# Attention layer of a two-layer language-model tower: query and key operands by spreading matmuls, and new orders on all engines

### What is the reference?

```python
h = jnp.take(L0_tok_embed_matrix, x, axis=0)            # (8, 256, 128)
qkv = _layernorm(h) @ qkv_w.T + qkv_b                   # 8 heads of 16
q, k, v = split(qkv.reshape(b, s, 8, 3, 16))
scores = jnp.einsum('bshc,bthc->bhst', q, k) * 16 ** -0.5
attn = softmax(scores)
h = h + jnp.einsum('bhst,bthc->bshc', attn, v).reshape(b, s, 128) @ out_w.T + out_b
logits = _layernorm(h) @ Wr + br                        # 8 experts, the best 2 of each token
# each token's row goes to a slot of its two experts (at most 640 rows per expert),
# then the experts, their weighted sum, the second attention and the second mixture of experts
```

### What does the change do?

- Queries and keys are projected once each in fp32 by head (`project`). ScalarE adds the bias and rounds to the high part (`high`), VectorE makes the low part (`low`).
- Matrices of ones and zeros (`spread`) then copy these rows to their places in the operands, by fp32r matmuls that add the high copies and the low copy in PSUM (`operands` on TensorE); ScalarE evicts two head groups at a time (`operands` on ScalarE).
- The value bias is multiplied by the output weights once, ahead of all rounds, and added to the output bias; ScalarE copies the values.
- ScalarE, not VectorE, copies the two turned inputs `xT` and `xsT` out of PSUM. VectorE, not GpSimd, makes the one-hot choices, in one instruction for four.
- Every engine has a new order and new lags; the weighting of values is split in four groups (`weigh`), each behind its own exponentials. Small matmuls move to other PSUM banks (bank 2 for turns, contexts, outputs; bank 1 for values, maxima, logits).
- GpSimd no longer waits for the end of a round's sends; VectorE waits for them, two rounds later, ahead of writing the same buffer. Waits on the first rounds are left out, and each group of steps has its own semaphore.

```diff
-        w_rep = sb("w_rep", [P, 2, G0, P])
         one = sb("one", [1, 1])
         first_use = sb("first_use", [1, 1])
-        bias_qk = sb("bias_qk", [P, 2, G0])
-        bias_lo = sb("bias_lo", [P, 2, G0])
+        bias_qk = sb("bias_qk", [P, 2])
         wo = sb("wo", [P, D])
-        bv_bc = sb("bv_bc", [P, D])
+        bv = sb("bv", [P, 1])
+        bv_cols = sb("bv_cols", [P, P])
...
-        hi_t = sb0("hi_t", [P, 2 * G0, L], F32R)
+        qk_hi = sb0("qk_hi", [P, 2, L], F32R)
+        qk_lo = sb0("qk_lo", [P, 2, L], F32R)
+        spread = sb0("spread", [P, 2, 2, H0, 4, C0], F32R)
...
+            for x, part, row in ((0, 0, 0), (0, 0, 1), (0, 1, 2), (1, 0, 0), (1, 0, 2), (1, 1, 1)):
+                dve.tensor_copy(spread[:, x, part, :, row], ident[:].rearrange("p (h c) -> p h c", h=H0))\
+                   .then_inc(dve_const, 1)
             dve.wait_ge(ld_w0, N_W0)
-            for x in range(2):
-                rows = w_rep[:, x].rearrange("p g (q r) -> p (g q) r", q=2)
-                for r in range(3):
-                    dve.tensor_copy(rows[:, :, 16 * r:16 * r + 16], wqkv[:, x]).then_inc(dve_const, 1)
-            for x in range(2):
-                dve.tensor_scalar(bias_lo[:, x], bias_qk[:, x], lo_rows[:, x:x + 1], None, ALU.mult)\
-                   .then_inc(dve_const, 1)
-
-        DVE_CONSTS = 25
+            dve.tensor_copy(bv_cols[:], bv[:].broadcast_to([P, P])).then_inc(dve_const, 1)
+
+            dve.wait_ge(bo_turned, 1)
+            dve.tensor_tensor(bo_bc[:], ps[:, 7, 0:D], bo_bc[:], ALU.add).then_inc(dve_const, 1)
...
+            pe.matmul(ps[:, 7, 0:D], bv_cols[:], wo[:], start=True, stop=True).then_inc(bo_turned, 1)
...
-            def sent(b, p, u):
-                scattered(pool, p, u, PF_POOL, scattered1)
-
-            skewed(pool, [(norm_route, 3), (residual, 1), (gather, 0), (send, 4), (norm_keys, 0), (rows_of, 3),
-                          (sent, 4)], B)
+                scatter(pool, b, p, FINISH1, xe1, E * CAP, scattered1)
+
+            skewed(pool, [(chosen_of, 5), (gather, 0), (rows_of, 5), (rstd_rows, 4), (residual, 1), (rstd_keys, 1),
+                          (send, 5)], B)
...
+            def low(b, p, u):
+
+                dve.wait_ge(*HIGH.at(b, "k"))
+                for x, name in enumerate("qk"):
+                    dve.scalar_tensor_tensor(qk_lo[:, x], ps[:, 0, x * L:(x + 1) * L], bias_qk[:, x:x + 1],
+                                             qk_hi[:, x].bitcast(F32), ALU.add, ALU.subtract)\
+                       .then_inc(*LOW.step(name))
...
-            skewed(dve, [(turned, 1), (finish, 4), (residual, 3), (rows_norm, 3), (keys, 1), (rows_turned, 3),
-                         (stats_keys, 0), (pick, 3), (queries, 1), (values, 1), (norm_keys, 0),
-                         (maxima((0,)), 1), (contexts, 2), (maxima((1,)), 1), (placed, 3), (maxima((2, 3)), 1),
-                         (less_parts, 1)], B)
+            skewed(dve, [(less_parts, 2), (low, 1), (placed, 4), (residual, 3), (finish, 4), (stats_keys, 0),
+                         (rows_norm, 3), (norm_keys, 0), (maxima(0), 1), (maxima(1), 1), (pick, 3), (maxima(2), 1),
+                         (contexts, 2), (maxima(3), 1)], B, peeled=2)
...
+            def high(b, p, u):
+                act.wait_ge(*QK_PE.at(b, "done"))
+                after(act, SPREAD[1], b - 1)
+                for x, name in enumerate("qk"):
+                    act.activation(qk_hi[:, x], ps[:, 0, x * L:(x + 1) * L], ACT.Identity,
+                                   bias=bias_qk[:, x:x + 1]).then_inc(*HIGH.step(name))
...
+            def operands(n):
+                dst, bank, g = ((k_op, 2, 0), (k_op, 0, 2), (q_op, 0, 0), (q_op, 1, 2))[n]
+
...
+                    act.activation(dst[:, p, g:g + 2].rearrange("p g t -> p (g t)"), ps[:, bank], ACT.Identity)\
+                       .then_inc(*OPS[n].step("done"))
...
-            skewed(act, [(high("k", 1, range(G0)), 1), (maxima, 2), (exps(range(G0)), 2),
-                         (high("q", 0, range(G0)), 1), (sums, 2), (weights, 3), (contexts, 2)], B)
+                       .then_inc(*WEIGHTS1.step(f"top{s}"))
+
+            skewed(act, [(high, 1), (contexts, 3), (values, 1), (maxima, 2), (operands(2), 1), (exps(0), 2),
+                         (exps(1), 2), (operands(0), 1), (exps(2), 2), (exps(3), 2), (rows_turned, 3),
+                         (operands(3), 1), (operands(1), 1), (sums, 2), (turned, 0), (weights, 3)], B)
...
+            def project(b, p, u):
+
+                pe.wait_ge(*XT_ACT.at(b, "done"))
+                after(pe, OPS[1], b - 1)
+                for x in range(2):
+                    mm = pe.matmul(ps[:, 0, x * L:(x + 1) * L], wqkv[:, x].rearrange("p h c -> p (h c)"), xT[:, p],
+                                   start=True, stop=True)
+                mm.then_inc(*QK_PE.step("done"))
...
+            def operands(n):
+                x, bank, first = ((1, 2, 0), (1, 0, 2), (0, 0, 0), (0, 1, 2))[n]
+
                 def part(b, p, u):
 
-                    if name == "k" and groups[0] == 0:
-                        pe.wait_ge(*PA_DVE.at(b, "xT"))
-                    for g in groups:
-                        if name == "q":
-                            pe.wait_ge(*PA_DVE.at(b, f"k{g | 1}"))
-                        pe.matmul(ps[:, 1 + g // 2, (g % 2) * L:(g % 2 + 1) * L], w_rep[:, x, g], xT[:, p],
-                                  start=True, stop=True).then_inc(*PA_PE.step(f"{name}{g}"))
+                    pe.wait_ge(*LOW.at(b, "k" if x else "q"))
+                    if n == 0:
+                        after(pe, RESIDUAL1, b - 2, "residual")
+                    elif n == 1:
+                        pe.wait_ge(*OPS[2].at(b, "done"))
+                    elif n == 2:
+                        pe.wait_ge(*LOW.at(b, "k"))
+                    elif isinstance(b, int) and b == 0:
+                        pe.wait_ge(*V_ACT.at(b, "done"))
+                    else:
+                        pe.wait_ge(*MT_ACT.at(b - 1, "done"))
+                    for i in range(2):
+                        heads = slice(2 * (first + i), 2 * (first + i) + 2)
+                        for part_no, src in enumerate((qk_hi, qk_lo)):
+                            rows = spread[:, x, part_no, heads].rearrange("p q r c -> p (q r c)")
+                            mm = pe.matmul(ps[:, bank, i * L:(i + 1) * L], rows, src[:, x],
+                                           start=(part_no == 0), stop=(part_no == 1))
+                    mm.then_inc(*SPREAD[n].step("done"))
...
+            def weigh(g):
+                def part(b, p, u):
+
+                    pe.wait_ge(*EXP[g].at(b, "done"))
+                    if g == 0:
...
-            skewed(pe, [(turn, 1), (project("k", 1, range(G0)), 1), (turn_max, 2), (scores((0, 1)), 2),
-                        (rows_turn, 3), (scores((2, 3)), 2), (logits, 3),
-                        (project("q", 0, range(G0)), 1), (values, 1), (weigh, 2), (row_scores((0, 1)), 1),
-                        (turn_sums, 2), (row_scores((2,)), 1), (places, 3), (turn_contexts, 2),
-                        (row_scores((3,)), 1), (outputs, 2)], B)
-
-
-        N_SENT1 = 16 * ST * K * B // 2
+                if isinstance(b, int) and b == B - 1:
+                    pe.wait_ge(*PLACE1.at(b - 1, "counts"))
+                else:
+                    pe.wait_ge(*CONTEXT.at(b + 1, "cn"))
+                route_places(pe, POS1, CHOSEN1, b, 7)
+
+            skewed(pe, [(weigh(3), 2), (logits, 3), (row_scores(2), 1), (turn, 0), (row_scores(3), 1),
+                        (turn_sums, 2), (project, 0), (turn_contexts, 2), (values, 0), (places, 3), (outputs, 2),
+                        (turn_max, 1), (operands(2), 0), (scores(0), 1), (scores(1), 1), (operands(0), 0),
+                        (operands(3), 0), (scores(2), 1), (weigh(0), 1), (scores(3), 1), (weigh(1), 1),
+                        (rows_turn, 2), (row_scores(0), 0), (operands(1), 0), (row_scores(1), 0), (weigh(2), 1)], B)
```

More of the change, by code:

```diff
@@ L64, in start, with after @@
         eng.sem_inc(self.sem, len(self.names) * self.ahead)
+def after(eng, steps, rnd, name=None):
+    if not isinstance(rnd, int) or 0 <= rnd < B:
+        eng.wait_ge(*steps.at(rnd, steps.names[-1] if name is None else name))
 def held(eng, sem, rnd):
@@ L388, in lm_tower @@
         scattered1 = [sem("scattered1_0"), sem("scattered1_1")]
[L389 to L407, removed]
-                                  "rkept", "gate"])
-        PF_POOL = steps("pf_pool", ["sent"])
+        bo_turned = sem("bo_turned")
@@ new lines, in lm_tower @@
+        GATHER = own("gather", ["ids"])
+        RESIDUAL0 = own("residual0")
+        RSTD0 = own("rstd0", ["eps", "rstd"])
+        CHOSEN1 = own("chosen1", ["chosen"])
+        ROWS1 = own("rows1", ["over", "pos base", "pos over", "picked0", "picked1", "row ids"])
+        RSTD1 = own("rstd1", ["rstd eps", "rstd"])
+        STATS0 = own("stats0", ["stats0", "stats1", "mean0", "mean1"])
```

(169 more changed lines are left out.)

288 lines of the change are left out of this document (138 added, 150 removed).

### What does the profiler show before the change?

How to read it: one execution, slowest core, us unless ns; L and a number is a source line. 1 busy time by engine, 2 the same in 40 slices (tenths; PEclk the granted TensorE clock), 3 DMA queues, 4 the chain that set the end, 5 groups by cost and what they waited for, 6 DMA issues and landing times.

```text
span 703.4 us, 12998 instructions
## 1 busy us (share of the span) xinstructions
PE 541.1 (77%) x3928; PEld 456.1 (65%) x3929; DVE 433.1 (62%) x1371; ACT 243.9 (35%) x517; POOL 335.9 (48%) x519
## 2 busy tenths in 40 slices
PE   1678787778613999955879999999999976179980
PEld 1455564556413999953667989788797965068870
DVE  4667668776441555335695979889796834335653
ACT  0345543445312444602314241523424121135540
POOL 6203544553451455533143555575757565516661
PEclk9888868887655999956999999999999987579995
DMA  1653436600002224010000000100000100013216
GB/s 39 256 202 100 129 124 281 264 23 17 16 16 70 60 68 166 26 52 23 1 16 1 16 16 2 32 12 4 15 0 17 61 16 15 31 50 84 84 55 179
DMA packets 33625, 46.42 MB, mean 66 GB/s; under 512 B 6422, under 2 KB 27805, under 8 KB 30896
## 3 DMA queue, kind: packets, MB, share of 16 engines
q1 hardware_dynamic: 28464, 36.43, 15.7%
q0 software_dynamic: 5120, 9.47, 4.1%
HBM read 22.62 MB, written 24.36 MB: 67 GB/s over the span
## 4 chain that ended last, share of the span: by engine, by line
PE 40%; DVE 22%; issue 16%; POOL 11%; ACT 4%; DMA 4%; SPq 1%; POOLq 1%; DVEq 0%; ACTq 0%
PE ps L1158 5%; DVE o L1446 4%; PE ps L1686 4%; DVE mx L851 3%; PE ps L1001 3%; POOL xe L670 3%; PE ps L1611 2%; PE ps L1691 2%; PE ps L1882 2%; PE ps L1622 2%; POOL y_lo L1296 2%; DMA emb<-in_embed,ids_s 2%; DVE stats_o L1454 2%; PE ps L1171 2%; DVE yT L1475 2%
## 5 line engine op out<-in xcount | busy, mean ns | idle before, releaser
L670 POOL DMA_INDIRECT xe<-xs,slot_u x64 | 64.9, 1014 | 21.0 <-issue 17.3
L1686 PE MATMUL ps<-y_hi,w_hi 128*128 128x256 f32 x256 | 64.7, 291 | 5.9 <-ACT y_hi L1566 5.9
L1255 POOL DMA_INDIRECT y<-ye,dst_u x40 | 40.2, 1005 | 53.1 <-issue 26.9
L1296 POOL TENSOR_TENSOR y_lo<-yT,y_hi 128x512 fp32r<-128x512 f32 x32 | 41.7, 1314 | 49.3 <-ACT y_hi L1566 49.2
L1686 PE MATMUL ps<-y_hi,w_lo 128*128 128x256 f32 x256 | 61.5, 279 | 0.0
L1566 ACT ACTIVATE y_hi<-yT 128x512 fp32r<-128x512 f32 x32 | 20.2, 632 | 113.3 <-DVE yT L1475 113.3
L1733 POOL DMA_INDIRECT y<-yo,dst_u x40 | 38.8, 971 | 37.1 <-DVE dst_u L1796 29.9
L1001 PE MATMUL ps<-xT,w_rep 128*128 128x256 f32 x128 | 47.0, 529 | 10.9 <-DVE xT L822 10.5
L943 ACT ACTIVATE hi_t<-ps,bias_lo,lo_rows 128x256 fp32r<-128x256 f32 x64 | 31.9, 561 | 66.2 <-PE ps L1001 66.0
L1686 PEld LDWEIGHTS ps<-y_hi,w_hi 128*128 128x128 f32 x256 | 48.2, 188 | 8.3 <-ACT y_hi L1566 5.2
L1686 PEld LDWEIGHTS ps<-y_hi,w_lo 128*128 128x128 f32 x256 | 48.1, 188 | 0.0
(11 more groups left out here) (263 smaller groups left out, 1442.7 us busy)
## 6 DMA issues: line engine op xcount, KB each, us to landing
xe<-zeros SPq DMA_DIRECT2D x10, 1024.0 KB, 3.9
xe<-xe SPq DMA_DIRECT2D x8, 325.0 KB, 3.2
xt<-xe SPq DMA_DIRECT2D x40, 65.0 KB, 1.8
y<-zeros SPq DMA_DIRECT2D x2, 1024.0 KB, 3.9
w1e<-in_w1e SPq DMA_DIRECT2D x2, 1024.0 KB, 5.0
w2e<-in_w2e SPq DMA_DIRECT2D x2, 1024.0 KB, 5.1
w<-in_w SPq DMA_DIRECT2D x2, 1024.0 KB, 5.4
wgu<-in_wgu SPq DMA_DIRECT2D x2, 1024.0 KB, 6.4
```

The lines of the kernel that those rows point to most:

```text
L670: pool.indirect_dma_start(out=rows, out_offset=bass.IndirectOffsetOnAxis(ap=slot_u[:, p, s, k:k + 1], axis=0), in_=xs[:, p, s, k], in_offs ...
L1255: pool.indirect_dma_start(out=y1, out_offset=bass.IndirectOffsetOnAxis(ap=dst_u[:, p, j:j + 1], axis=0), in_=ye[:, p, j], in_offset=None, ...
L1296: pool.tensor_tensor(y_lo[:, 2 * m:2 * m + 2], yT[:, 2 * m:2 * m + 2], y_hi[:, 2 * m:2 * m + 2].bitcast(F32), ALU.subtract).then_inc(*QC_P ...
L1686: pe.matmul(ps[:, 3 + n, 0:L], w[:, hd, n * P:(n + 1) * P], y_hi[:, hd], start=(hd == 0 and w is not w1_lo), stop=False)
```

### What were the times without the change?

| what | before |
|---|---|
| time, median of 3 runs | 706.33 us (704.64 to 707.05) |
| the profiled execution's own time | 705.12 us |
| its span in the profile | 703.4 us |
| TensorE matmuls busy in the whole span | 541.1 us (77%) |
| VectorE, ScalarE, GpSimd busy in the whole span | 433.1, 243.9, 335.9 us |
| TensorE's granted clock, mean of the run | 0.857 of full speed |

### What did the forecast say?

The prediction took the layer to be bound by a chain between engines in each of eight rounds, not one engine's work. 27 us of idleness and 6 us of TensorE work off 706 gave 673 us, range 648 to 698.

### What happened to the run time?

Run time went down by 7.0%.

The kernel took 657.38 us (655.44 to 658.28, 4 runs) against 706.69 us beside it: a ratio of 0.930, 95% interval 0.927 to 0.933, 49 us less. The profiled span fell from 703.4 to 656.5 us. Nearly all of it (46.7 of 46.9 us of span) lies in the changed layer.

What follows compares the result with a forecast made beforehand.

Steps and rivals of the forecast that it cites:

- The bound: First attention layer with routing, 15 to 205 us: no engine full, a chain between engines in each of eight rounds.
- The idle time: TensorE in the layer: new orders let one round's work fill another's waits, taking away 27 of 50 us of idleness.
- its reason for the rest: Only a little over half of TensorE's idleness goes, because the four score banks still pass between maxima and exponentials.
- The busy time: TensorE in the layer: some 12 us less work after the new projections and spreads, of which perhaps 6 on the path.
- the sum: Whole kernel: 27 us of idleness and 6 us of work make 33 us; 706 - 33 = 673 us.
- its spreads were forecast at 23 us: TensorE: sixteen spreading matmuls a round, 128 in all, at 0.18 us each like score matmuls of 256 columns.
- VectorE's work: VectorE in the layer: loses 48 of its 64 subtractions, 20 us, and some copies, which go to ScalarE.
- The other side: In-order TensorE stops at added hand-overs of shared banks, 0.9 us more in each round: about 715 us; slower 0.09.
- a longer preparation: Added 2 us in the case of a slower kernel, besides the extra waiting in eight rounds.

### Why the time fell by half as much again as forecast

The main cause of the measured 49 us is the new orders, with the small moves that came along with them (copies, one-hot choices, value bias, waits for sends): one round's work fills another's waits, so that in the loop TensorE hardly stops and keeps its clock, 94% busy at a granted clock of 1.00 after against 77% at 0.80 before. With the old projection put back into the kernel after, all else as it is, it still took 681.0 us, 26 us less than the kernel before, at a granted clock of 0.98 in the loop; with the new projection alone in the old orders it took 704.2 us, 3 us less. The other 24 us come with the new projection once the orders are new. In the profiled executions 17.6 us of them lie in the layer.

**The bound.** The prediction said that no engine is full, and that a chain of hand-overs inside a round bounds the layer. That no engine was full held: TensorE was idle for 50.1 of 190 us before, and of its two named waits, 14.1 us for the row maxima and 10.5 us for the turned input, 0.3 and 0.5 us are left after. But the chain was not only inside a round, and not free of TensorE's own speed. VectorE also waited 12.2 us in four rounds for embeddings that GpSimd gathered behind an earlier round's routing; with the gather alone moved ahead, a round fell from 21.7 to 20.4 us. And in the old orders a faster clock alone was worth time, as told below.

**The idle time.** The prediction took 27 us of TensorE's idleness away; the trace shows 29.0 us. That they lie so close is partly luck, since its reason for the rest was wrong: it expected waits at the score banks between maxima and exponentials. In the steady rounds TensorE waits for neither, only 0.9 us of 15.4 are idle, and 13.1 us of what is left lie in the last 28.6 us of the layer, where no later round fills in.

**The busy time is the step that failed.** The prediction let TensorE's work shrink by 12 us and put 6 us of that on the path. Its busy time in the layer fell by 16.0 us; with the 29.0 us of idle time that is the 45 us by which the layer's main stretch got shorter, so the term that the sum held at 6 us measured 16.0. And the prediction added up durations without asking at which clock they were taken. Before, the granted clock of TensorE fell to 0.50, the 1.2 GHz level, in each of the loop's four rounds, at or behind stops of 0.4 to 1.4 us for the row maxima, and before the stop of 1.0 to 2.3 us for the turned input began; it stayed there for some 7 us, in one of four rounds for 14. The kernel before, in stretches of 2 us (length, busy us of PE, PEld, DVE, ACT, POOL, clock, DMA):

```profile
110.00:112.00 2.00, 1.30 (x15) 0.93 (x14) 1.97 (x5) 0.38 (x1) 0.37 (x2) 1.00 0.99 410
112.00:114.00 2.00, 0.83 (x6) 0.45 (x5) 1.97 (x3) 0.00 (x0) 0.90 (x5) 0.60 0.29 119
114.00:116.00 2.00, 0.89 (x2) 0.80 (x3) 1.48 (x11) 0.00 (x0) 0.00 (x0) 0.50 1.08 446
116.00:118.00 2.00, 2.00 (x6) 1.55 (x6) 1.45 (x8) 0.77 (x2) 0.00 (x0) 0.50 0.32 131
118.00:120.00 2.00, 1.32 (x5) 0.63 (x3) 0.89 (x4) 1.31 (x4) 1.72 (x4) 0.69 0.97 401
120.00:122.00 2.00, 1.58 (x18) 1.21 (x18) 2.00 (x7) 1.16 (x3) 1.12 (x2) 1.00 0.32 131
```

Its timeline shows the same eight records at both levels, queries first, keys behind the stops:

```profile
103.07 1.97 PE L1001 MATMUL ps<-xT,w_rep 128*128 128x256 f32 x8
...
109.57 0.50 PE L1023 MATMUL ps<-k_op,q_op 64*128 64x256 f32 x4 [0.79 <-DVE mx L851]
...
111.32 0.50 PE L1023 MATMUL ps<-k_op,q_op 64*128 64x256 f32 x4 [0.70 <-DVE mx L851]
...
112.31 0.53 PE L990 MATMUL ps<-ident,xn 128*128 128x128 f32 x2
115.11 3.78 PE L1001 MATMUL ps<-xT,w_rep 128*128 128x256 f32 x8 [2.28 <-DVE xT L822]
```

The query records took 1.97 us and the key records 3.78 us. At full clock, the old projections take 2 x 1.97 = 3.9 us a round and the new ones with their spreads 1.0 + 2.5 = 3.5 us. So the rewriting itself (its spreads were forecast at 23 us and took 20) hardly spares TensorE anything: 0.4 us a round, 3 us in all. The 47.0 us that the old projections took over eight rounds are 5.9 us a round, 2.0 us above the full clock's 3.9; most of what TensorE sheds is half clock. It sheds more of that than the 16.0 us show, since splitting the weighting of the values costs it 1.2 us a round more (last section). The Trainium skill's page "TensorE: Matmul & The Clock Gate", Part 1, says that the throttled state is the default and activity releases it; the traces agree in the mean, with 0.77 over the layer before, where TensorE was 74% busy, and 1.00 in the loop after, where it was 94% busy.

That this clock is worth time was tested in the old orders. They were given the gather ahead of the routing, the new projection and the input copy on ScalarE, and took 698.2 us, with TensorE 82% busy at 0.72. Five idle matmuls a round, set ahead of four stops, brought the clock to 0.91 and the time to 680.5 us, though they add work and take no wait away; in the profiled executions the layer ended 13.4 us earlier. In the kernel before itself, three idle matmuls ahead of the wait for the turned input gave only 3 us. Its round still waited for the late embeddings (12.0 us in four rounds), and the clock still fell elsewhere (0.88); which of the two kept the gain away was not tested. What the fillers gave is not a share of the 49 us to be added up: in the steady rounds after, there is hardly a stop to fill.

**VectorE's work.** The prediction let VectorE shed 20 us of subtractions and gave that no worth of its own. In the old orders that is right. In the new orders, with the old projection, VectorE was 86% busy and TensorE waited for its operands: TensorE was idle for 2.1 us a round, 1.0 of them waiting for VectorE's key operands, against 0.9 us after. TensorE's own work is near in both: 70.1 of 80 us busy at a round of about 17 us is 15 us a round, against 14.5 us after. So most of the further gain is read as VectorE's relief; no run took that work away alone.

**The other side.** The prediction's strongest way to a slower kernel was that in-order TensorE would stop at more hand-overs. None over 0.5 us is seen in the steady rounds. Its 2 us of a longer preparation did not come either: the first projection starts at 15.20 us before and at 15.24 us after.

**What stays open.** Which piece of the orders does it. Splitting the weighting into four parts between the exponentials does not: with the four together at the end of a turn the kernel took 655.3 us. That run also shows that a further cut of TensorE's busy time need not count in full: from 15 to 160 us it was 112.9 us against 123.9, 11.0 us less, and the layer ended 5.4 us earlier. GpSimd's earlier gather, alone, gave 0.7% and the input copy nothing that can be told from zero. The shift of the rounds against each other, the banks and the other small moves were not taken apart further.

### What carries over to other kernels?

Where several engines hand work to each other in a loop, one relief can show little until the order lets the busiest engine run through; judge a part by what bounds it in the final order (the new projection was worth 3 us in the old orders and 24 us in the new). Where TensorE's busy time is to be summed, look at the granted clock of the rows first, and price work at the clock that the new schedule will have. A row that looks 82% busy may be an engine that runs more than half of its time at half speed (0.72 here), with short stops between.

### What did the runs show of the hardware that was not expected?

The clock also fell behind stops far shorter than the stretch of half clock that followed. In the old orders with the earlier gather, the new projection and the input copy moved, it fell twice in the round looked at. At 88.5 us it fell behind a stop of 2.6 us, and was back at 95.4 us. At 102.2 us it fell again, where the stops named since then were of 0.4 and 0.7 us and TensorE was busy for 1.06 and 1.51 us of the two stretches of 2 us around (99 to 103 us). This time it stayed at 0.50 until 119 us, although TensorE did not stop after 109.6 us. In the kernel before it fell likewise at 112.4 us, behind stops of 0.79 and 0.70 us and before the stop of 2.28 us began.

Splitting the weighting by exponentials costs TensorE time. These matmuls write 32 partitions each; two head groups together use four different quarters of the partitions, one group only two. The timeline after, of a group alone (8 records) and of two groups (16), and the timeline of the run with all four groups together (32):

```profile
77.65 1.06 PE L1137 MATMUL ps<-pT,v_ext 128*32 128x256 f32 x8
...
82.22 1.09 PE L1137 MATMUL ps<-pT,v_ext 128*32 128x256 f32 x16
```

```profile
109.45 1.97 PE L1137 MATMUL ps<-pT,v_ext 128*32 128x256 f32 x32
```

Two quarters take 1.06 us for 8 records, four quarters 1.09 us for 16 and 1.97 us for 32: 0.13 us each against 0.07 and 0.06 us. Split as after, the four groups of a round take 1.06 + 1.06 + 1.09 = 3.2 us, against 1.97 us together. The Trainium skill's page "TensorE: Matmul & The Clock Gate", Part 3, says that matmuls whose outputs lie in different 32-partition groups run at the same time; the traces agree, with a factor of two between two quarters and four.
